# Pair products on one core: every other chunk of W in two loads, of 120 and of 8 partitions

### What does this kernel compute?

```
x: (2048, 24, 128)   W: (276, 128, 128)
pi, pj = all pairs (i, j) with i < j of 24 fields
xi, xj = x[:, pi, :], x[:, pj, :]
p = einsum('bpe,pef->bpf', xi, W) * xj
```

### Which lines change?

From the fourth chunk on, each odd-numbered chunk of W (33 of 69) is loaded by two DMAs from ScalarE's queue, one of partitions 0 to 119 and one of 120 to 127, and each adds 16 to the buffer's semaphore. The wait ahead of the rounding of W counts 32 for such a chunk. The bytes, the buffers and the order of the work stay as they are.

```diff
+W_PART = 120
...
+        def in_parts(c):
+            return c >= W_SLOTS and c % 2 == 1
+
+        def w_landed(c):
+            return sum(32 if in_parts(k) else 16 for k in range(c % W_SLOTS, c + 1, W_SLOTS))
...
             def load_w(c):
                 act.wait_ge(w_split, W_CHUNK * (c - W_SLOTS + 1))
-                act.dma_start(w_sb[c % W_SLOTS][:], w[:, c * W_CHUNK:(c + 1) * W_CHUNK, :]).then_inc(
-                    w_loaded[c % W_SLOTS], 16)
+                slot, pairs = w_sb[c % W_SLOTS], slice(c * W_CHUNK, (c + 1) * W_CHUNK)
+                if in_parts(c):
+                    act.dma_start(slot[:W_PART], w[:W_PART, pairs, :]).then_inc(w_loaded[c % W_SLOTS], 16)
+                    act.dma_start(slot[W_PART:], w[W_PART:, pairs, :]).then_inc(w_loaded[c % W_SLOTS], 16)
+                else:
+                    act.dma_start(slot[:], w[:, pairs, :]).then_inc(w_loaded[c % W_SLOTS], 16)
...
-                    act.wait_ge(w_loaded[c % W_SLOTS], 16 * (c // W_SLOTS + 1))
+                    act.wait_ge(w_loaded[c % W_SLOTS], w_landed(c))
```

### What does the profiler show before the change?

One profiled execution on the slowest core, in us unless ns is written; L12 is line 12 of the kernel. 1 busy time (PEld: TensorE's weight loads), 2 busy tenths in 40 slices (PEclk: granted clock), 3 DMA queues, 4 the chain that ended last, 5 costly groups with the idle time before them and its releaser, 6 DMA issues.

```text
span 814.7 us, 9242 instructions
## 1 busy us (share of the span) xinstructions
PE 768.9 (94%) x3312; PEld 624.3 (77%) x3312; DVE 687.6 (84%) x587; ACT 163.2 (20%) x409; POOL 266.3 (33%) x379
## 2 busy tenths in 40 slices
PE   6999999999999989979989898999999999999994
PEld 4888888888888768767777676778888888888883
DVE  3999999899998868868777786899999999999894
ACT  5322222212221111202211222131221212212200
POOL 6643333323332231313313332342332333223310
PEclk9999999999999989999999999999999999999998
DMA  8999999999999999999999999999999999999997
GB/s 344 427 430 426 426 430 428 428 429 425 427 429 426 431 426 426 430 426 416 407 402 401 406 401 366 393 387 409 411 429 426 418 425 429 415 425 432 427 421 309
DMA packets 37773, 337.46 MB, mean 414 GB/s; under 512 B 4192, under 2 KB 4192, under 8 KB 14048
## 3 DMA queue, kind: packets, MB, share of 16 engines
q1 hardware_dynamic: 25488, 299.64, 87.0%
q10 hardware_dynamic: 12240, 37.23, 12.3%
HBM read 47.45 MB, written 289.41 MB: 413 GB/s over the span
## 4 chain that ended last, share of the span: by engine, by line
PE 59%; DMA 31%; DVE 6%; issue 1%; POOL 1%; ACT 0%; DVEq 0%
DMA out_dram<-pages 31%; PE prod_ps L287 20%; PE prod_ps L288 20%; PE prod_ps L289 20%; DVE pages L384 5%; DMA pages<-x_dram 0%; DVE x_lo L359 0%; POOL x_lo L251 0%; POOL w_lo L243 0%; DVE pages L389 0%; ACT x_hi L328 0%; DVEq L161 0%
## 5 line engine op out<-in xcount | busy, mean ns | idle before, releaser
L384 DVE TENSOR_TENSOR pages<-prod_ps,pages 128x1024 f32<-128x1024 f32 x550 | 646.5, 1217 | 88.7 <-DMA out_dram<-pages 64.5
L287 PE MATMUL prod_ps<-x_hi,w_hi 128*128 128x512 f32 x1104 | 436.5, 395 | 34.2 <-DVE pages L384 20.0
L288 PE MATMUL prod_ps<-x_lo,w_hi 128*128 128x512 f32 x1104 | 433.4, 393 | 0.0
L289 PE MATMUL prod_ps<-x_hi,w_lo 128*128 128x512 f32 x1104 | 433.2, 392 | 0.0
L243 POOL TENSOR_TENSOR w_lo<-w_sb,w_hi 128x128 fp32r<-128x128 f32 x276 | 131.7, 478 | 492.7 <-ACT w_hi L315 492.7
L287 PEld LDWEIGHTS prod_ps<-x_hi,w_hi 128*128 128x128 f32 x1104 | 209.3, 190 | 92.0 <-issue 32.4
L289 PEld LDWEIGHTS prod_ps<-x_hi,w_lo 128*128 128x128 f32 x1104 | 209.3, 190 | 44.5
L288 PEld LDWEIGHTS prod_ps<-x_lo,w_hi 128*128 128x128 f32 x1104 | 209.6, 190 | 41.9
L315 ACT CAST w_hi<-w_sb 128x128 fp32r<-128x128 f32 x276 | 82.2, 299 | 598.2 <-PE prod_ps L289 596.2
L251 POOL TENSOR_TENSOR x_lo<-pages,x_hi 128x512 fp32r<-128x512 f32 x99 | 136.0, 1376 | 31.2 <-ACT x_hi L328 28.0
L328 ACT CAST x_hi<-pages 128x512 fp32r<-128x512 f32 x132 | 81.8, 622 | 27.6 <-PE prod_ps L289 14.0
## 6 DMA issues: line engine op xcount, KB each, us to landing
out_dram<-pages SPq DMA_DIRECT2D x117, 2048.0 KB, 18.9
out_dram<-pages SPq DMA_DIRECT2D x41, 1024.0 KB, 12.1
pages<-x_dram ACTq DMA_DIRECT2D x19, 1024.0 KB, 11.8
w_sb<-w_dram ACTq DMA_DIRECT2D x66, 256.0 KB, 9.8
pages<-x_dram SPq DMA_DIRECT2D x8, 1024.0 KB, 15.2
pages<-x_dram SPq DMA_DIRECT2D x4, 256.0 KB, 4.0
out_dram<-pages SPq DMA_DIRECT2D x4, 256.0 KB, 9.4
w_sb<-w_dram SPq DMA_DIRECT2D x3, 256.0 KB, 5.4
```

Source lines behind the costliest of these rows:

```text
L287: nc.tensor.matmul(prods[:, cols(b)], hi[:], x_hi[g % X_SLOTS][:], start=True, stop=False)
L288: nc.tensor.matmul(prods[:, cols(b)], hi[:], x_lo[g % X_SLOTS][:], start=False, stop=False)
L289: nc.tensor.matmul(prods[:, cols(b)], lo[:], x_hi[g % X_SLOTS][:], start=False, stop=True).then_inc(prod_ready, 1)
L384: nc.vector.tensor_tensor(page[k][:, half], prod_ps[q % 2][:, half], src[:, half], ALU.mult).then_inc(piece_done, 1)
```

### What were the times without the change?

| what | value |
|---|---|
| time, median of 3 runs | 816.84 us (816.76 to 817.1) |
| the profiled execution: its time, its span | 816.59 us, 814.7 us |
| TensorE busy (matmuls) | 768.9 us, 94% of the span |
| VectorE busy | 687.6 us, 84% |
| ScalarE, GpSimd busy | 163.2 us, 266.3 us |
| HBM read, written | 47.45 MB, 289.41 MB |

### Faster or slower?

Change in run time: +0.58%.

The changed kernel takes 821.8 us (821.23 to 822.28) against 816.88 us: ratio 1.0058, 95% interval 1.0047 to 1.0069, so 4.9 us or 0.6% slower. The profiled execution took 821.83 us, with a span of 819.9 us.

A forecast was written before the change was run, and what follows sets the result against it. The prediction took TensorE to bound most of the run, but stores waiting for the last DMA engine to matter from 200 to 500 us; 816.8 - 7 = 810 us, range 802 to 818.

The forecast's parts named there:

- that a store waits for the last engine, and that this matters from 200 to 500 us: From 200 to 500 us: stores land with the last of 16 engines; TensorE idles 23.8 us, VectorE waits 59.6 us.
- that a load of 120 rows leaves an engine out: In the split W chunks: 120 rows leave out the last engine, assumed without a row, sparing it 0.54 MB, about 21 us.
- The step that failed: In DMA traffic: if one engine holds all instruction traffic, it has 0.59 MB extra, 2.8% more; the split spares that engine.
- the gain of 7 us: Before 510 us: of some 13 us spared on one engine, half counted as TensorE idle time won back, 816.8 - 7.
- The prediction's rival: In stores: with instruction traffic on other engines, eight that gain rows delay every store some 2 us, 819 us; slower 0.15.
- The second term that was missing: On ScalarE's queue: the 33 additional issues lie off the path, as W is waited for nowhere; no time was counted.

### Why was the prediction wrong?

**The main cause.** One of the 16 DMA engines falls behind the others, every store waits for it, and the split gives this very engine more work. Call it the late engine. Each of the 33 chunks of W that come in two loads brings it one more row of 2 KB (120 rows over fifteen engines are eight each, as 128 over 16 were, and of the other 8 it takes one) and one more completion, the small packet with which an engine reports that its part has landed. With the 8 rows as one load, issued only after the rounding of x, the kernel took 820.91 us. With that work taken off the late engine (the 8 rows issued at the same place, but as two loads of 4, in which it has no part), it took 817.97 us: 2.9 us less, the largest part of the 4.9 us by which the change is slower.

How the 2.9 us divide between the row and the completion is only partly known. With parts of 112 and 16 rows, the second also issued after the rounding, the late engine has its old 8 rows and still the second completion, and the kernel took 819.08 us. By that the row is worth about 1.8 us and the completion about 1.1 us, an estimate, since the other engines' shares change too. Per chunk that is 55 and 34 ns, where a 2 KB packet of W lasts 87 ns and a completion 9 ns in the trace, on the mean. By this estimate the completion costs more than its packet's time; why stays open.

**What held: that a store waits for the last engine, and that this matters from 200 to 500 us.** In the kernel before, the last of a store's 16 landings came 6.9 us after the 15th, for stores issued from 420 to 480 us; after the change it came 8.7 us after it. TensorE's idle time from 200 to 500 us went from 23.8 to 25.8 us. The lag alone does not give the time, though: with 112 and 16 rows it was 8.4 us, and yet the kernel was faster than the changed one by 2.3 us and more.

**What held: that a load of 120 rows leaves an engine out.** The trace has 231 more completions, 33 x (15 + 8 - 16): fifteen engines for 120 rows, eight for 8. This is as the Trainium skill has it, "DMA: Bandwidth & Descriptors", section "Why a DMA increments its semaphore by 16 and not by 1": the largest number of engines up to 16 that divides the rows. The trace's packets agree, and also for loads of 112, 16 and 4 rows.

**The step that failed: that the spared engine is the late one.** The prediction supposed that all instruction traffic (0.59 MB) lies on one engine, that it makes this engine late, and that it is the engine which a load of 120 rows leaves out. No row of before said where the late engine is, and the gain of 7 us rested on it. Chunks in two loads, issued from 433 to 512 us, show two late landings (6.9 to 7.2 and 7.6 to 7.9 us after the issue, the others within 4.7 us), so the late engine carries a part of the 8 rows. The spared one was not last, and the 0.54 MB taken off it won no time. Instruction traffic does not explain all of the lateness either: from 91 to 120 us no instruction packet moves, and yet in the kernel before the lag of the stores that landed from 95 to 117 us rose from 0.12 to 0.79 us. Why this engine is slower stays open.

**The prediction's rival was right in its mechanism and too small.** It said that the eight engines that gain rows delay every store, by some 2 us, which gives 819 us; its condition, that the instruction traffic lies on other engines, is not shown. Measured, the late engine's share is 2.9 us. The rival's sum counted the bytes up to 510 us and no completions. After 540 us the lag builds up again, and the last stores wait for it: the end of the span came 10.7 us after the last product before, and 11.6 us after it with the 8 rows issued after the rounding of x.

**The second term that was missing: ScalarE's queue.** The 33 additional issues were put off the path because nothing waits for W. But ScalarE rounds x behind them. The second issue took 520 ns at the median and up to 1.87 us, and at three points where TensorE takes up the next field's x it kept TensorE waiting. With the second load issued after the rounding of x, the kernel took 820.91 us, 0.9 us less; with parts of 112 and 16 rows the same move brought 0.4 us, within the spread of the runs. The trace shows 2.3 us lost at those points. At the end 1.7 us come back, since the late engine caught up in the pauses: its lag for stores issued from 660 to 780 us was 0.89 us, against 2.88 us with the later issue.

**What is left.** 0.9 + 2.9 = 3.8 us of 4.9 us are accounted for. The last 1.1 us belong to the kernel with two loads of 4 (817.97 against 816.87 us), and no run shows their cause. A split that is even in bytes, 112 and 16 rows with the second load after the rounding of x, stays 2.2 us slow, so additional loads cost time even when no engine carries more bytes. The Trainium skill says of two transfers to disjoint partition halves not to bother ("DMA: Bandwidth & Descriptors", "Rules for kernel authors"); here the parts are of 112 and 16 rows, not halves, and the time agrees: 819.08 against 816.87 us.

### What carries over to other kernels?

Before rows are moved from one DMA engine to another, find out which engine is late: the landings of a DMA's engines on its semaphore show it, and a load that uses only some of the engines tells which group the late one is in. Here the split could take work only off an engine outside the group that the small load uses, and the late one was inside it. An additional small load is not free when the path does not wait for its data: it takes a place on each engine that it uses and in the queue that issues it, ahead of whatever that engine does next.

### What was not expected of the hardware?

- The engines do not finish alike: in the kernel before, where every DMA runs on all 16, one of them landed its part 6.9 us after the 15th for stores issued from 420 to 480 us. The mean busy share of 1.00 to 1.01 from 200 to 500 us does not show it.
- An issue of a DMA from ScalarE's queue right behind another took up to 1.87 us, where the single issues of the kernel before took 334 ns at the median and at most 1.22 us.
- A pause of TensorE can be part of a gain elsewhere: 2.3 us lost where ScalarE's second issue kept TensorE waiting cost only 0.9 us of the time, since the late engine caught up meanwhile.
